# Unread TensorE products and a new order of the first loads in a four-layer gated cross-attention and expert kernel

## The edit

The loads of the first 128 columns of wv0 and wq0 are issued right behind x and ident, on one semaphore; the context follows, then the small loads, then the other columns of both. ScalarE makes the weights' high parts first, and the context's in two halves; the copy of the rest of wv0 (`first_hi(2, 3)`) goes behind the first queries. VectorE splits the weights first, then each half of the context. TensorE makes the second batch's first keys behind the first queries.

The unread products: 3 and 2 in slot 0 of the narrow loop, 2, 2, 1, 2, 1, 1, 3, 3 in slots 8 to 15 (where slots 10 to 15 wait ahead of them for what their part of the first batch's output needs), 2 behind the loop, 6 and 4 more at the start of layer 0, and more ahead of the tokens of the expert blocks: 43 for 41, 18 for 15 (three times), and 8 for 5 behind the first router's product.

```diff
@@ -319,11 +319,13 @@
 
             load(x[:, :, :], "x", d_x)
             load(ident[:], "ident", d_ident)
+            for i, name in ((2, "wv0"), (0, "wq0")):
+                sp.dma_start(wst[:, i, 0:P], io[name][:, 0:P]).then_inc(d_v0, 16)
             load(ctx32, "ctxT", d_ctx)
-            load(wst[:, 2, :], "wv0", d_v0)
-            load(wst[:, 0, :], "wq0", d_w[0])
             for dst, name in FIRST:
                 load(dst, name, d_first)
+            for i, name in ((2, "wv0"), (0, "wq0")):
+                sp.dma_start(wst[:, i, P:], io[name][:, P:]).then_inc(d_w[0], 16)
             for dst, name in MISC:
                 load(dst, name, d_misc)
             load(wo[0][:], "wo0", d_wo[0])
@@ -837,6 +839,18 @@
                 else:
                     narrow_out_project(t)
 
+            def warm_tail(j):
+
+                if j >= 10:
+                    t, step = (j - 10) // 3, (j - 10) % 3
+                    if step == 0 and t > 0:
+                        pe.wait_ge(s["s_x"], NARROW_X + t)
+                    elif step > 0:
+                        pe.wait_ge(*((s["n_on"], t + 1) if step == 1 else (s["n_ot"], t + 1)))
+                    else:
+                        pe.wait_ge(s["n_kf"], 4 + len(SPREADS))
+                keep_warm(X_BANK, TAIL_WARM[j - len(SPREADS)])
+
             def narrow_slot(j):
 
                 more = j + 2 < QUADS
@@ -846,13 +860,20 @@
                     narrow_scores_T(0, 0)
                     next_spread(0)
                     narrow_scores(2, 0)
+                    keep_warm(4, 3)
                     narrow_scores(2, 1)
+                    keep_warm(4, 2)
                     narrow_scores_T(0, 1)
                     return
                 if more:
                     narrow_scores(j + 2, 0)
                 if j < len(SPREADS):
                     next_spread(j)
+                elif j == len(SPREADS):
+                    pe.wait_ge(s["n_kf"], 4 + len(SPREADS))
+                    warm_tail(j)
+                else:
+                    warm_tail(j)
                 maxima_to_columns(j)
                 if more:
                     narrow_scores(j + 2, 1)
@@ -909,6 +930,7 @@
                 narrow_attend(last, range(KT), slice(0, P)).then_inc(s["n_PV"], 1)
                 for t in (2, 3):
                     heads_to_tokens(t, range(GROUPS - 1))
+                keep_warm(7, 2)
                 pe.wait_ge(s["n_exp"], 4 * QUADS)
                 pe.wait_ge(s["n_ou"], last + 1)
                 narrow_attend(last, range(KT), slice(P, SQ)).then_inc(s["n_PV"], 1)
@@ -942,16 +964,21 @@
                     pe.wait_ge(s["s_split"], SPLIT_DONE[a])
                 pe.wait_ge(s["s_ctxl"], 1)
                 keys(a, 0, 0)
-                keys(a, 0, 1)
+                if a > 0:
+                    keys(a, 0, 1)
                 if a > 0:
                     start_output(a)
                 if a > 0:
                     transpose_tokens(s["s_xn"], NT * 2 * a, 1, 6)
                     keep_warm(1, 2)
                 first_queries(a)
-                keep_warm(4, 2)
+                if a == 0:
+                    pe.wait_ge(s["s_ctxl"], 2)
+                    keys(a, 0, 1)
+                keep_warm(4, 2 if a else 8)
                 for u in range(AHEAD):
                     if a == 0 and u == 2:
+                        keep_warm(4, 4)
                         start_output(a)
 
                         pe.wait_ge(s["s_xc"], 1)
@@ -990,7 +1017,7 @@
                     product_hi(f, 0, second)
 
             def route_by_expert(f):
-                transpose_tokens(s["s_xn"], NT * (2 * f + 1), 5, (41, 15)[f])
+                transpose_tokens(s["s_xn"], NT * (2 * f + 1), 5, (43, 18)[f])
                 if f in HIDDEN_FROM:
                     keep_warm(5, 1)
                     begin_hidden(f)
@@ -1006,7 +1033,7 @@
                     for c in range(2):
                         hidden_chunk(f, c)
                 else:
-                    keep_warm(5, 5)
+                    keep_warm(5, 8)
                 pe.wait_ge(s["s_pr"], f + 1)
                 for j in range(QT):
                     mm = pe.transpose(bank[2][0:B * EC_E, j * P:(j + 1) * P],
@@ -1079,7 +1106,7 @@
                 mm.then_inc(s["s_cb"], 1)
 
             def route_by_token(f):
-                transpose_tokens(s["s_xn"], NT * (2 * f + 1), 6, 15)
+                transpose_tokens(s["s_xn"], NT * (2 * f + 1), 6, 18)
                 if f in HIDDEN_FROM:
                     keep_warm(6, 1)
                     begin_hidden(f)
@@ -1290,7 +1317,7 @@
             def first_hi(k0, k1):
 
                 for k in range(k0, k1):
-                    act.wait_ge(d_v0 if k == 0 else d_w[0], 16)
+                    act.wait_ge(*((d_v0, 32) if k < 2 else (d_w[0], 32)))
                     act.activation(first_weights[k][1], first_weights[k][0], ACT.Copy).then_inc(s["s_hi0"], 1)
 
             def narrow_hi(r):
@@ -1359,7 +1386,7 @@
             def attention(a):
                 if a == 0:
                     token_copies(2 * a)
-                    first_hi(2, 3)
+                    act.wait_ge(d_first, FIRST_LOADED)
                     keys_hi(a, 0, 0)
                 else:
                     keys_hi(a, 0, 0)
@@ -1367,6 +1394,8 @@
                     load_table(ACT.Exp)
                     token_copies(2 * a)
                 first_queries_hi(a)
+                if a == 0:
+                    first_hi(2, 3)
                 exponentials(a, 0, 0)
                 if a == 0:
                     keys_hi(a, 0, 1)
@@ -1414,10 +1443,10 @@
                         act.wait_ge(s["m_cw"], f - 1)
                         act.activation(cwT[:], bank[1][:], ACT.Copy).then_inc(s["m_cwT"], 1)
 
+            first_hi(0, 2)
             act.wait_ge(d_ctx, 16)
-            act.activation(ctxH[:], ctx32, ACT.Copy).then_inc(s["s_ctxh"], 1)
-            first_hi(0, 2)
-            act.wait_ge(d_first, FIRST_LOADED)
+            for b in range(B):
+                act.activation(ctxH[:, b * SK:(b + 1) * SK], ctx32[:, b * SK:(b + 1) * SK], ACT.Copy).then_inc(s["s_ctxh"], 1)
             for a in range(LAYERS):
                 if a == NARROW:
                     narrow_attention()
@@ -1465,12 +1494,17 @@
 
             def split_first():
 
-                dve.wait_ge(s["s_ctxh"], 1)
-                dve.tensor_tensor(ctxL[:], ctx32, ctxH[:], ALU.subtract).then_inc(s["s_ctxl"], 1)
                 for k in range(2):
                     src, hi, lo = first_weights[k]
                     dve.wait_ge(s["s_hi0"], k + 1)
                     dve.tensor_tensor(lo, src, hi, ALU.subtract).then_inc(s["s_split0"], 1)
+                context_lo(0)
+
+            def context_lo(b):
+
+                at = slice(b * SK, (b + 1) * SK)
+                dve.wait_ge(s["s_ctxh"], b + 1)
+                dve.tensor_tensor(ctxL[:, at], ctx32[:, at], ctxH[:, at], ALU.subtract).then_inc(s["s_ctxl"], 1)
 
             def layernorm(n, between=None):
                 moments(lambda t: x[:, t, :], s["s_mv"], n == 6)
@@ -1651,8 +1685,9 @@
                 if a == 0:
                     layernorm(2 * a)
                     split_first()
+                    tokens_lo(a)
+                    context_lo(1)
                     dve.wait_ge(d_first, FIRST_LOADED)
-                    tokens_lo(a)
                     keys_lo(a, 0, 0)
                     first_queries_lo(a)
                 else:
@@ -1878,6 +1913,7 @@
 
 
 NARROW_X = 5
+TAIL_WARM = [2, 2, 1, 2, 1, 1, 3, 3]
 CW_AT = {2: 8, 3: 6}
 HIDDEN_SPLIT = {1: 32, 2: 37, 3: 55}
 SPLIT_DONE = [2, 2 + 3 * PAIRS, 5 + 3 * PAIRS, 8 + 3 * PAIRS]
```

## What the kernel has to compute

```python
x = x + tanh(g_xattn[0]) * L0_xattn(layernorm(x), ctx)   # bias, concatenation with the query, layernorm of the output
x = x + tanh(g_ffn[0])   * L0_ffn(layernorm(x))          # 8 experts, each takes its top 64 of 256 tokens, gelu
x = x + tanh(g_xattn[1]) * L1_xattn(layernorm(x), ctx)
x = x + tanh(g_ffn[1])   * L1_ffn(layernorm(x))          # silu(g) * u, 8 experts
x = x + tanh(g_xattn[2]) * L2_xattn(layernorm(x), ctx)   # 16 heads of 8: the narrow layer
x = x + tanh(g_ffn[2])   * L2_ffn(layernorm(x))          # top 4 of 16 experts for each token, and a shared one
x = x + tanh(g_xattn[3]) * L3_xattn(layernorm(x), ctx)
x = x + tanh(g_ffn[3])   * L3_ffn(layernorm(x))          # top 4 of 16 experts, and a shared one

def xattn(x, ctx):       # the core of all four
    q, k, v = heads(x @ Wq), heads(ctx @ Wk), heads(ctx @ Wv)
    return (softmax(q @ k.T * scale) @ v) @ Wo
```

## The kernel as it stood

| what | value |
|---|---|
| device time, three runs | 662.11, 666.43, 666.93 us (median 666.43) |
| profiled execution | 664.72 us, span 662.6 us |
| granted TensorE clock, mean | 0.981 of full |
| PE / PEld / DVE / ACT / POOL busy | 608.0 / 381.8 / 484.8 / 412.0 / 304.3 us |
| chain that ended last, by engine | PE 68%, DVE 16%, issue 7%, POOL 4%, ACT 3% |
| narrow attention | about 380 to 465 us of the span |
| unread products (line 564) | 107, 0.21 us apart at full clock |

### Its profile

The page is one execution under the profiler, slowest core; times in us unless marked ns, Lnnn a source line. Parts: engine busy times, 40 slices in busy tenths (PEclk is TensorE's granted clock), DMA queues, the critical chain, the costliest instruction groups (busy, mean ns, idle before and its releaser), DMA issues.

```text
span 662.6 us, 15042 instructions
## 1 busy us (share of the span) xinstructions
PE 608.0 (92%) x4666; PEld 381.8 (58%) x4666; DVE 484.8 (73%) x1172; ACT 412.0 (62%) x875; POOL 304.3 (46%) x550
## 2 busy tenths in 40 slices
PE   7799999989898899999989988888897999999887
PEld 2466666664394566666644843345463666666545
DVE  4698888845826888888739679971567888888453
ACT  4688888740125878878619236953536878778452
POOL 2366666651001666666638432210253665556243
PEclk9899999999999999999999999976999999999999
DMA  5580000000006000000000400000000000000000
GB/s 162 200 373 0 0 0 0 0 1 1 0 2 220 1 1 0 0 0 0 2 1 0 164 1 1 2 2 1 1 1 0 2 0 0 0 0 0 1 1 16
DMA packets 8060, 19.19 MB, mean 29 GB/s; under 512 B 2516, under 2 KB 4824, under 8 KB 7384
## 3 DMA queue, kind: packets, MB, share of 16 engines
q1 hardware_dynamic: 8024, 18.71, 7.7%
HBM read 18.44 MB, written 0.26 MB: 28 GB/s over the span
## 4 chain that ended last, share of the span: by engine, by line
PE 68%; DVE 16%; issue 7%; POOL 4%; ACT 3%; DMA 1%; SPq 1%; POOLq 0%; DVEq 0%
PE bank L647 13%; PE bank L667 13%; PE bank L577 10%; PE bank L636 5%; PE bank L639 5%; PE bank L675 3%; PE bank L1166 3%; PE bank L1136 2%; DVE nmax L1596 2%; POOL prob L443 2%; DVE wk L1740 2%; PE bank L791 2%; DVE m L1739 2%; DVE LK L1499 1%; PE bank L752 1%
## 5 line engine op out<-in xcount | busy, mean ns | idle before, releaser
L443 POOL TENSOR_SCALAR prob<-prob,prec 128x512 f32<-128x512 f32 x192 | 132.3, 692 | 131.5 <-DVE prec L1531 126.3
L1260 ACT ACTIVATE prob<-bank,nmax 128x512 f32<-128x512 f32 x192 | 131.9, 687 | 31.6 <-DVE nmax L1526 18.7
L647 PE MATMUL bank<-ident,prob 128*128 128x128 f32 x768 | 120.8, 280 | 12.1 <-POOL prob L443 12.1
L647 PEld LDWEIGHTS bank<-ident,prob 128*128 128x128 f32 x768 | 84.7, 141 | 52.4 <-issue 25.1
L1526 DVE TENSOR_REDUCE nmax<-bank 128x1 f32<-128x512 f32 x128 | 87.2, 682 | 16.0 <-PE bank L639 14.3
L667 PE MATMUL bank<-PT,V 128*64 128x256 f32 x768 | 94.1, 386 | 2.8 <-ACT V L1241 2.8
L1536 DVE COPY PT<-bank 128x512 f32<-128x512 f32 x96 | 66.0, 687 | 32.1 <-PE bank L647 30.5
L636 PE MATMUL bank<-LK,TQ 128*128 (+1 forms) x192 | 72.8, 379 | 3.8 <-ACT prob L1260 2.5
L667 PEld LDWEIGHTS bank<-PT,V 128*64 128x64 f32 x768 | 50.9, 136 | 42.0 <-issue 21.5
L639 PE MATMUL bank<-LK,LQ 128*128 (+1 forms) x192 | 72.8, 379 | 1.4 <-DVE LQ L1516 1.4
L1241 ACT ACTIVATE V<-bank 128x512 f32<-128x512 f32 x48 | 28.7, 597 | 56.4 <-PE bank L577 56.2
(11 more groups left out here) (316 smaller groups left out, 1192.9 us busy)
## 6 DMA issues: line engine op xcount, KB each, us to landing
w<-in_w SPq DMA_DIRECT2D x2, 2048.0 KB, 13.0
wst<-in_wv SPq DMA_DIRECT2D x3, 512.0 KB, 6.0
wst<-in_wq SPq DMA_DIRECT2D x3, 512.0 KB, 3.9
wo<-in_wo SPq DMA_DIRECT2D x2, 512.0 KB, 9.8
wst<-in_wk SPq DMA_DIRECT2D x2, 512.0 KB, 4.6
wg<-in_wg SPq DMA_DIRECT2D x1, 1024.0 KB, 17.8
wu<-in_wu SPq DMA_DIRECT2D x1, 1024.0 KB, 19.7
wd<-in_wd SPq DMA_DIRECT2D x1, 1024.0 KB, 21.9
```

The lines of the kernel that those rows point to most:

```text
L443: pool.tensor_scalar(prob[:, u % 4, :], prob[:, u % 4, :], prec[:, u:u + 1], 1.0, ALU.mult, ALU.mult).then_inc(s["s_pn"], 1)
L647: mm = pe.transpose(bank[T_BANK[u % 2]][:, kt * P:(kt + 1) * P], prob[:, u % 4, kt * P:(kt + 1) * P], ident[:])
L1260: act.activation(prob[:, u % 4, :], bank[S_BANK[u % 2]][:], ACT.Exp, bias=nmax[:, u:u + 1], scale=SCALES[a] if BIASED[a] else 1.0, accum_o ...
```

## Expected

Bounds taken: small loads behind weights at the start, VectorE in narrow slots, low-clock TensorE at that loop's end. Terms -2.5 - 0.7 - 3.7 + 0.4 = -6.5 us, from 666.4 to 659.9; predicted 660.0, range 655.5 to 665.0.

## Measured

Faster: a run takes 1.1% less time than it did.

The changed kernel takes 659.96 us (median of 4 runs, 657.53 to 661.93); the kernel before took 666.68 us beside it (662.11 to 667.85). The ratio is 0.9891, with a 95% interval from 0.9842 to 0.9939. Timed once more with the experiments it took 658.73 us against 666.97 us, a ratio of 0.9869 (0.9835 to 0.9904). It is faster by about 1.2%. Eleven of the 58 executions of the kernel before that were timed beside the experiments lay over 1.5% above the fastest of their group; the ratios, and the 47 runs spoken of further down, leave them out, while the medians of that kernel hold them. The profiled execution took 657.53 us, span 655.0 us, with a mean granted clock of 1.0 where before it was 0.981.

The account below looks back on a forecast made before the run.

Parts of the forecast that it names:

- The total: Whole kernel: 6.5 us less, from 666.4 to 659.9 us, predicted as 660.0; chance 0.48 for faster by over 1%.
- Narrow layer: Narrow loop's end, 440 to 460 us: shrinks to about 14.5 us at full clock, 4.6 us net, counted as 3.7.
- those eight: Unread products of the narrow loop's last two slots and behind them, where TensorE sets the pace: 1.7 us, half hidden under exponentials.
- the dip may only move: Narrow layer: the low clock may come back elsewhere, so 3.7 us of gain were counted and not 4.6.
- Other additions: Two or three more products ahead of the tokens, and 8 for 5 at the first router: cost 0.4 us together.
- Loads and order at the start: First layer: small loads ahead of most weights, weight copy behind the queries; keys come about 2.5 us earlier.
- Clock at the start: 24 to 30 us, granted clock 0.78: the ten products added before should mend most of that, 0.7 us.
- The way in which it could have been slower: Narrow layer: clock falls anyway, 22 unread products cost 0.43 us each, waits stop the maxima; 673 us, slower-by-over-1% chance 0.03.

## Afterwards

### Why the prediction was right

**The main cause of the gain is TensorE's clock, which the unread products (whose results nobody uses) hold up, in the narrow layer above all.** Over 47 runs of the kernel before, timed with the experiments, the mean granted clock was 0.981 and the mean time 665.1 us, and from run to run the time fell by 4.5 us for each 0.01 of clock. Ten runs of the changed kernel had 0.995 and 659.4 us: 1.4 x 4.5 is 6.4 us, and 5.7 were measured. In its profile no stretch of the narrow layer is below full clock, where before TensorE was at 0.50, which is 1.2 GHz, from 440 to 446 and from 452 to 458 us. The direct test is the run in which only the narrow layer's 22 unread products were taken out, with every wait left in its new place: 663.86 us, 0.13% below the kernel before (from 0.42% below to 0.17% above), and the clock at 0.50 again from 442 to 454 us.

The clock is not all of it. All unread products on the old order of loads also had a mean clock of 0.995, and took 662.0 us on average against 659.0 for the changed kernel beside it. These 3 us come with the new order of the start; 2.0 of them are seen at the end of the first attention, and the cause of the rest stays open.

- **The total**, 660.0 us with a range from 655.5 to 665.0, against 659.96 measured: right. That it came within 0.1 us is in part luck, as errors in the parts cancel: in the profiles the narrow layer gave 0.9 us more than the 3.7 counted and the other additions cost nothing, while 1.05 us were lost to a wait of VectorE that no term held and about 0.4 us outside the profile's span.
- **Narrow layer, 4.6 us if the clock holds, 3.7 counted.** In the profiles this layer went from 68.9 to 64.3 us, 4.6 us. That the unread products there cost time themselves was right too: those in the last slots and behind the loop stand in the chain that ended last. I counted those eight as 1.7 us, half hidden; in that chain they take 2.07 us, so this term was too small by up to 1.2 us and the gain from the full clock by as much. The deduction "the dip may only move" was right in kind and too small for this part alone: with it alone on the kernel before, the time fell by 0.35%, or 2.3 us, to 664.08 us (1.4 by the medians), as the clock fell at 461 us, right behind the layer, and the block there took 28.5 us instead of 26.4.
- **Other additions, put down as a cost of 0.4 us: this term was wrong.** I took them as products that overrun the tokens' arrival by 0.3 us. Behind the narrow layer it takes 1.46 us before and 1.47 us after from the start of the reciprocal roots to the first transposed tokens, so nothing overran. At the first router the transposes begin 0.06 us behind the values that they wait for, with eight products at full clock, where the five of before, at the low clock, held them back for 0.38 us. With the old numbers of these products put back the kernel took 660.95 us, so no cost is seen; whether they gain anything is not clear of the noise.
- **Loads and order at the start, 2.5 us.** The first exponential came 2.4 us sooner in the two profiles, with the small loads and the weight copy out of the chain, so the mechanism is right. Its size was somewhat less: three other profiles of the old order have this exponential at 16.56 to 16.76 us and not at 17.14, all six of the new order at 14.74 to 14.90, and with all products on both orders the new one is 2.0 us ahead behind the first attention. In the end time it depends on the other parts. The new order alone took 666.40 us, 0.25% more than before, after a dip at 633 to 639 us. With all unread products on the old order the kernel took 662.71 us against 658.73 beside it. And about 0.4 us of the gain is lost outside the span: time minus span is on average 2.0 to 2.3 us in the kernels with the old order of loads and 2.4 to 2.5 in those with the new one.
- **Clock at the start, 0.7 us for the ten products.** Between the first exponential and the first attend product the profile gained 1.1 us more. Over ten profiles this stretch takes 17.35 to 17.39 us with the products, at full clock, and 17.35 to 19.20 without them, at 0.50 to 0.94 from 18 to 24 us, 0.9 us more on average. So the step was right up to the first attend product. With these products taken out of the changed kernel the time was 659.50 us in four runs, so at the end it isn't seen.
- **The way in which it could have been slower**, that the clock falls all the same and every unread product is paid at the low clock, didn't come about with all parts in place. Part of it is seen with the narrow layer's part alone: there the 15 products behind the layer took 5.00 us instead of 3.40, and the tokens' transposes began 4.5 us behind the last addition to x instead of 3.4.

The gains of the parts can't be added. By the ratios the narrow part alone gives 2.3 us, the changed kernel without the narrow products 0.9, the new order alone a loss of 1.7, and the whole change 7.3 and 8.7 in its two comparisons. A dip that one part removes can come back in a stretch behind it. Products there lessen the chance of that and don't rule it out: with the narrow part and the expert blocks' products on the old start, the clock still fell at 464 us in the profiled run.

### What to carry to other kernels

Read the granted clock in windows of a few microseconds before pricing anything: a stretch in which TensorE is busy throughout at 0.50 is time that unread products can buy back, if they are put into the idle gaps ahead of it and where another engine sets the pace. After closing one gap, look at the blocks behind it, since the dip moves; and judge a part by repeated runs with the clock beside the time, as one kernel's runs here differ by 4 to 12 us, mostly through dips. One profile can mislead in the same way: of two profiles of the same start without its products, one shows no loss and the other 1 us. An earlier start of a few microseconds is worth checking at the end too, since everything behind it meets at another moment.

### What the runs showed of the hardware

**An instruction of VectorE waits for GpSimd's, and for how many differs from profile to profile.** In layer 1 VectorE marks the picked tokens (`mk`, 16 x 256, float32) while GpSimd multiplies tiles back to back, about 1.25 us each. In layer 0, where GpSimd is idle, the instruction takes 0.28 us. In layer 1 it took 0.80 us in the kernel before, 2.02 and 2.04 in the two profiles of the changed kernel, 3.30 with the old order of loads and all unread products, and 2.02 to 2.05 in the six other profiles. Timeline, the kernel before:

```profile
364.04 0.80 DVE L1741 TENSOR_SCALAR mk<-wk 16x256 f32<-16x256 f32 x1
364.66 2.94 POOL L468 TENSOR_TENSOR V<-V,hS 128x512 f32<-128x512 f32 x2
```

The changed kernel:

```profile
359.90 2.02 DVE L1776 TENSOR_SCALAR mk<-wk 16x256 f32<-16x256 f32 x1
...
360.52 2.54 POOL L470 TENSOR_TENSOR V<-V,hS 128x512 f32<-128x512 f32 x2
```

The old order with all products:

```profile
363.23 3.30 DVE L1762 TENSOR_SCALAR mk<-wk 16x256 f32<-16x256 f32 x1
363.87 2.51 POOL L468 TENSOR_TENSOR V<-V,hS 128x512 f32<-128x512 f32 x2
```

In each it ends about 0.15 us behind the end of one of GpSimd's instructions: the one that was running when it was issued (it ends where the next begins, 364.66), the next one (360.52 + 1.27), and the third (363.87 + 2.51). In all three it is issued 0.62 to 0.64 us ahead of the end of the running one, so that doesn't tell which it will be. The 1.2 us between 0.80 and 2.02 account for the 1.05 us that the changed kernel's profile lost between 166 and 395 us: it is 4.1 us ahead when this instruction starts, and 2.9 when the next one does. The profile of before had the shortest wait of all ten. The 3.30 us are a part of what the old order lost. The Trainium skill, "SBUF — State Buffer", section "SBUF: two separate sides", says that VectorE, in instructions that run in a two-port mode or have two inputs in SBUF, and GpSimd share a pair of ports under an exclusive lock: whichever starts first holds it for its whole instruction, and the other is blocked. The trace agrees, with 0.28 us alone against 0.80 to 3.30 us beside GpSimd, and with `MAX8` and `MATCH_REPLACE8`, which take 0.42 and 0.40 us in both layers. That the waiting instruction ends behind the first, the second or the third of GpSimd's, as if passed over by one or two of them, is what these profiles add. No run took GpSimd's work away there, so this reading rests on how the ends line up.

**The clock's dips differ between runs of one program.** Nine of ten runs of one kernel fell into two heaps 4 us apart with mean clocks of 0.995 and 0.990, and the kernel before ran once in 657.87 us with 0.992, as fast as the changed one. The change hardly makes the quickest run quicker (657.34 us is its own); it makes such runs usual.
